# Resequencing per-bank work on four engines, and dropping two DMA guards, in a mixer-and-experts kernel

### What does this kernel compute?

```python
# x (8, 1024, 256) f32; 4 mixers, 2 of them for each token; 8 experts, one for each of the 8 batches
def block(x):
    z = layernorm(x)
    logits = z @ gate_W;  comb = softmax over the top 2 of 4 logits
    g, v, d = z @ Wg[m] + bg[m], z @ Wv[m] + bv[m], z @ Wd[m] + bd[m]     # for each mixer m
    h = linear_scan(sigmoid(g) * tanh(v), decay=0.001 + 0.998 * sigmoid(d))   # along the sequence
    x = x + layernorm(sum over m of comb[m] * h[m])
    u = layernorm(x);  z = layernorm(u) * ln_g + ln_b
    probs = softmax(batchnorm(mean over tokens of z) @ Wr + br);  e = argmax(probs)
    y = (relu(z @ W_down[e] + b_down[e]) @ W_up[e] + b_up[e]) * probs[e]
    return x + layernorm(y)
```

### What was edited?

It moves work between bank numbers on ScalarE and TensorE, and between planes on VectorE, in the first, the steady and the last batch. It also takes out the guards by which the transposing DMAs waited for `plane_added[1]`, and the addition of plane 2 waited for both transposes. No instruction that computes is added or removed. The diff, each part cut to the changed lines and their neighbours:

```diff
@@ -391,8 +391,6 @@
...
                 for a, split, moved in ((0, x_split_hi, xh_moved), (1, x_split_lo, xl_moved)):
-                    sp.wait_ge(plane_added[1], 16 * nx.n)
-                    sp.sem_inc(split_seen, 1)
                     sp.wait_ge(split, done(nx) - C)
@@ -472,11 +470,6 @@
...
-                if p == 2 and not bt.cut:
-                    pool.wait_ge(xh_moved, 16 * bt.n + 16)
-                    pool.sem_inc(add_go, 1)
-                    pool.wait_ge(xl_moved, 16 * bt.n + 16)
-                    pool.sem_inc(add_go, 1)
                 pool.wait_ge(weighed, PLANES * bt.n + PLANES * (c or 0) + p + 3)
@@ -663,20 +656,19 @@
                         high_matrix(0, VALUE)
...
                         high_x(bt, 1)
-                    if i == 3:
+                    if i == 2:
                         high_gate_weights()
-                    if i == 6:
+                    if i == 4:
                         mixer_high(2)
-                    if i == 7:
+                        mixer_high(3)
+                    if i == 5:
                         shares(bt)
-                        mixer_high(3)
-                    if i == 21:
+                    if i == 22:
                         normalise_x(nx, tiles(0))
-                    if i == 25:
                         normalise_x(nx, tiles(1))
...
                         high_rows_x(nx, 0)
-                    if i == 30:
+                    if i == 27:
                         high_rows_x(nx, 1)
@@ -691,9 +683,8 @@
                         high_u(pv, 0)
...
                         high_u(pv, 1)
-                    if i == 23:
+                    if i == 24:
                         normalise_x(nx, tiles(0))
-                    if i == 24:
                         router_sigmoids(pv)
@@ -707,19 +698,16 @@
                         high_h(pv, 0)
...
                         high_h(pv, 1)
-                    if i == 43:
+                    if i == 44:
+                        shares(nx)
+                    if i == 45:
                         act.wait_ge(xh_moved, 16 * nx.n)
...
                         act.wait_ge(y_scaled, pv.n + 1)
-                        scale_rows(pv, (0, 1), normed)
-                    if i == 44:
-                        shares(nx)
-                        scale_rows(pv, (2, 3), normed)
-                    if i == 45:
-                        scale_rows(pv, (4, 5), normed)
-                    if i == 46:
-                        scale_rows(pv, (6, 7), normed)
+                        scale_rows(pv, (0, 1, 2), normed)
                     evacuate(bt, i, bank, False)
+                scale_rows(pv, (3, 4, 5), normed)
+                scale_rows(pv, (6, 7), normed)
@@ -727,18 +715,17 @@
                         normalise_t(pv, tiles(0))
...
                         normalise_t(pv, tiles(1))
+                    if i == 14:
                         high_u(pv, 0)
-                    if i == 15:
                         high_u(pv, 1)
-                    if i == 17:
+                    if i == 21:
                         router_sigmoids(pv)
-                    if i == 23:
+                    if i == 24:
                         hidden_part(pv, 0)
-                    if i == 24:
                         hidden_part(pv, 1)
-                    if i == 25:
+                    if i == 26:
                         high_h(pv, 0)
-                    if i == 27:
+                    if i == 28:
                         high_h(pv, 1)
@@ -757,8 +744,9 @@
                         scale_rows(pv, (6,), late_rows)
...
                         scale_rows(pv, (7,), late_rows)
+                    if i == 47:
+                        normalise_first_t(bt)
                     evacuate(bt, i, bank, False)
-                normalise_first_t(bt)
                 high_u(bt, 0)
@@ -1028,8 +1016,8 @@
             low_matrix(0, DECAY)
...
             x_moments(first, 1)
+            copy_vecs()
             low_x(first, 0)
-            copy_vecs()
             low_matrix(0, VALUE)
@@ -1106,33 +1094,33 @@
                 prep = linker(prep_link, 0)
...
                 mixer_low(1)
+                prepare_down(prep, 0)
                 set_ones()
...
                 mixer_low(2)
+                copy_weights(bt, True)
                 mixer_low(3)
-                copy_weights(bt, True)
+                prepare_router(prep)
+                prepare_down(prep, 1)
                 prepare_up_biases(prep)
-                prepare_router(prep)
-                prepare_down(prep, 0)
                 multiply(bt, pcs[0])
...
                 scan(bt, pcs[1])
+                scale_x(nx)
                 weigh(bt, pcs[1])
-                scale_x(nx)
-                prepare_down(prep, 1)
                 multiply(bt, pcs[2])
...
                 weigh(bt, pcs[2])
-                prepare_hidden_biases(prep)
                 multiply(bt, pcs[3])
...
                 low_rows_x(nx)
+                prepare_hidden_biases(prep)
                 rank_mixers(nx)
@@ -1146,8 +1134,8 @@
                 weigh(bt, pcs[6])
...
                 scan(bt, pcs[7])
+                copy_weights(nx, False)
                 weigh(bt, pcs[7])
-                copy_weights(nx, False)
@@ -1157,8 +1145,8 @@
                 weigh(bt, pcs[0])
...
                 t_moments(pv)
+                scale_t(pv)
                 x_moments(nx)
-                scale_t(pv)
                 multiply(bt, pcs[1])
@@ -1168,9 +1156,9 @@
                 weigh(bt, pcs[2])
...
                 route_logits(pv)
-                route_pick(pv)
                 multiply(bt, pcs[3])
                 scan(bt, pcs[3])
+                route_pick(pv)
                 weigh(bt, pcs[3])
@@ -1185,14 +1173,14 @@
                 y_moments(pv)
...
                 scale_y(pv)
+                weights_of(nx)
                 multiply(bt, pcs[6])
...
                 weigh(bt, pcs[6])
-                weights_of(nx)
-                copy_weights(nx, False)
                 multiply(bt, pcs[7])
...
                 weigh(bt, pcs[7])
+                copy_weights(nx, False)
                 finish(pv)
@@ -1210,10 +1198,10 @@
                 multiply(bt, pcs[2])
...
                 weigh(bt, pcs[2])
+                low_u(pv)
                 multiply(bt, pcs[3])
...
                 weigh(bt, pcs[3])
-                low_u(pv)
                 route_logits(pv)
@@ -1222,10 +1210,10 @@
                 multiply(bt, pcs[5])
...
                 weigh(bt, pcs[5])
+                join_h(pv, 0)
                 multiply(bt, pcs[6])
...
                 weigh(bt, pcs[6])
-                join_h(pv, 0)
                 join_h(pv, 1)
@@ -1248,10 +1236,10 @@
                 weigh(bt, pcs[11])
...
                 t_moments(bt, 0)
+                scale_t(bt, 0)
                 multiply(bt, pcs[12])
...
                 weigh(bt, pcs[12])
-                scale_t(bt, 0)
                 multiply(bt, pcs[13])
@@ -1262,16 +1250,16 @@
                 scan(bt, pcs[15])
...
                 a_moments(bt, 1)
+                low_u(bt, 0)
                 residual(bt, 1)
...
                 normalise("t", t_rows(bt), t_scaled, u_ready, bt, 1)
-                low_u(bt, 0)
+                route_logits(bt)
+                finish_late(pv, None)
                 low_u(bt, 1)
-                route_logits(bt)
+                join_h(bt, 0)
                 route_pick(bt)
-                finish_late(pv, None)
-                join_h(bt, 0)
                 join_h(bt, 1)
@@ -1436,15 +1424,15 @@
                 for i, bank in enumerate(banks(bt)):
...
                         turn_vecs()
-                    if i == 1:
+                    if i == 2:
                         turn_x(bt, 1)
-                    if i == 5:
+                    if i == 6:
                         first_gates(bt)
...
                         turn_weights(bt)
-                    if i == 15:
+                    if i == 21:
                         hidden_bias()
-                    if i == 38:
+                    if i == 36:
                         pe.wait_ge(experts_ready, 6)
@@ -1456,34 +1444,34 @@
                         turn_planes(pv, (4, 5, 6, 7))
...
                         turn_u(pv)
-                    if i == 23:
+                    if i == 26:
                         route(pv)
-                    if i == 28:
+                    if i == 29:
                         down(pv)
-                    if i == 38:
+                    if i == 40:
                         up(pv)
-                    if i == 39:
                         gates(nx)
...
                 for i, bank in enumerate(banks(bt)):
-                    if i == 2:
+                    if i == 3:
                         turn_planes(pv, (4, 5, 6, 7))
+                    if i == 15:
+                        turn_u(pv)
                     if i == 16:
-                        turn_u(pv)
-                    if i == 19:
                         route(pv)
```

(5 more changed lines are left out.)

### Where does the old version spend its time?

The page is one execution under the profiler, slowest core; times in us unless marked ns, Lnnn a source line. Parts: engine busy times, 40 slices in busy tenths (PEclk is TensorE's granted clock), DMA queues, the critical chain, the costliest instruction groups (busy, mean ns, idle before and its releaser), DMA issues. The chain is left out here.

```text
span 684.1 us, 10311 instructions
## 1 busy us (share of the span) xinstructions
PE 611.7 (89%) x3259; PEld 314.6 (46%) x3259; DVE 588.0 (86%) x1096; ACT 460.6 (67%) x789; POOL 102.3 (15%) x103
## 2 busy tenths in 40 slices
PE   2989999999999989999999989999999998999342
PEld 1454454445544545445544544445544553545321
DVE  6699599998899978998899978998999988869766
ACT  3627755896579665896579665996579666667313
POOL 2002011301121101301121101201121102212101
PEclk9979999999999999999999999999999999999755
DMA  8651637053713635053813745153713742301112
GB/s 225 148 185 32 154 61 241 21 111 75 261 49 63 130 137 180 17 110 71 266 43 69 129 134 177 27 108 63 270 40 73 124 165 84 58 15 32 31 60 74
DMA packets 74914, 73.77 MB, mean 108 GB/s; under 512 B 36166, under 2 KB 66154, under 8 KB 74858
## 3 DMA queue, kind: packets, MB, share of 16 engines
q1 hardware_dynamic: 69676, 56.30, 28.7%
q0 software_dynamic: 5184, 16.78, 13.2%
HBM read 38.85 MB, written 8.52 MB: 69 GB/s over the span
## 5 line engine op out<-in xcount | busy, mean ns | idle before, releaser
L1344 PE MATMUL ps_main<-xh,w_hi 128*128 128x512 f16 x768 | 293.2, 382 | 9.7 <-issue 5.6
L1344 PE MATMUL ps_main<-xh,w_lo 128*128 128x512 f16 x768 | 293.2, 382 | 0.0
L1344 PE MATMUL ps_main<-xl,w_hi 128*128 128x512 f16 x768 | 293.1, 382 | 0.0
L896 DVE TENSOR_TENSOR_SCAN hid<-decay_s,hid 128x1024 f32<-128x1024 f32 (+1 forms) x64 | 138.2, 2159 | 6.6
L581 ACT ACTIVATE hid<-ps_main,vecs 128x512 f32<-128x512 f32 x128 | 88.9, 695 | 66.9 <-PE ps_main L1344 66.2
L581 ACT ACTIVATE decay_s<-ps_main,vecs 128x512 f32<-128x512 f32 x128 | 89.0, 696 | 59.6 <-PE ps_main L1344 58.3
L1344 PEld LDWEIGHTS ps_main<-xh,w_hi 128*128 128x128 f16 x768 | 76.2, 99 | 99.0 <-issue 8.2
L1344 PEld LDWEIGHTS ps_main<-xl,w_hi 128*128 128x128 f16 x768 | 75.5, 98 | 92.0 <-issue 2.4
L581 ACT ACTIVATE gate_s<-ps_main,vecs 128x512 f32<-128x512 f32 x128 | 88.6, 692 | 40.3 <-PE ps_main L1344 39.1
L1344 PEld LDWEIGHTS ps_main<-xh,w_lo 128*128 128x128 f16 x768 | 75.5, 98 | 85.8 <-issue 1.7
L914 DVE TENSOR_TENSOR hid<-gate_s,hid 128x1024 f32<-128x1024 f32 (+1 forms) x72 | 79.5, 1104 | 6.5 <-ACT hid L581 6.0
(11 more groups left out here) (139 smaller groups left out, 592.7 us busy)
## 6 DMA issues: line engine op xcount, KB each, us to landing
comb_all<-comb_dram SPq DMA_DIRECT2D x32, 512.0 KB, 5.0
hid<-hid POOLq DMA_DIRECT2D x28, 512.0 KB, 4.6
x_in<-in_L_attn_x SPq DMA_DIRECT2D x16, 512.0 KB, 7.6
resid<-in_L_attn_x SPq DMA_DIRECT2D x8, 1024.0 KB, 6.3
out<-resid SPq DMA_DIRECT2D x7, 1024.0 KB, 5.5
hid<-hid POOLq DMA_DIRECT2D x8, 256.0 KB, 3.3
expert<-experts SPq DMA_DIRECT2D x8, 192.5 KB, 2.2
w_stage<-in_L_attn_Wg SPq DMA_DIRECT2D x4, 256.0 KB, 3.9
```

Of the source, the lines that this page charges most:

```text
L896: dve.tensor_tensor_scan(states(pc), staged(decay_s, pc, pc.c), states(pc), start, ALU.mult, ALU.add).then_inc(scanned, 1)
L1344: ins = pe.matmul(ps_main[:, i % BANKS], w[:, 3 * m + kind, k, half * P:(half + 1) * P], v[:, bt.par, span(c), k], start=(n == 0), stop=(n ...
```

### How long did it take before?

| | |
|---|---|
| median of 3 runs | 685.93 us (685.49 to 686.73) |
| profiled execution | 685.93 us, span 684.1 us |
| TensorE products, busy | 611.7 us (89%) |
| VectorE, busy | 588.0 us (86%) |
| ScalarE, busy | 460.6 us (67%) |
| GpSimd, busy | 102.3 us (15%) |
| window 140 to 620 us: TensorE busy in each 80 us | 77.58, 75.08, 78.12, 75.47, 78.16, 75.27 |
| same windows: VectorE busy | 73.46, 70.47, 73.31, 70.91, 73.41, 65.45 |
| window 28 to 31 us: TensorE busy, share of the DMA engines | 1.36 of 3.00 us, 0.33 |
| window 620 to 640 us: VectorE busy | 19.13 of 20.00 us |

### Faster or slower?

Change in run time: +1.0%.

The changed kernel takes 692.98 us (median of 4 runs, 691.83 to 695.04); the kernel before takes 686.16 us in the same comparison (685.49 to 686.73). The ratio is 1.0103, with a 95% interval of 1.0074 to 1.0133. 682.6 us was forecast.

A forecast was written before the change was run, and what follows sets the result against it. TensorE was taken to bound the kernel, with VectorE and single transfers carrying the tail. From 685.9 us, first batch -0.5, steady batches -4.5 and tail +1.7 gave 682.6 us, range 677.5 to 688.

The forecast's parts named there:

- The last batch, forecast to be almost untouched up to its tail: Last batch: only its tail got a term, about +1.7 us, from late additions, the last bank and earlier scale_t.
- VectorE now waits for root_t in place, which its slack takes up.: Steady batches: VectorE's wait of about 1.6 us a batch for root_t was claimed to be absorbed by its slack.
- 0.5 us for this and the last bank together: Tail: the last bank behind turn_u and the earlier scale_t were to cost some 0.5 us more.
- Waits for u_split and for the expert mostly go,: Steady batches: later route and down mostly remove waits of 2.9 and 2.2 us; about -4.5 us in all there.
- Scaling rows after the last bank takes away the wait for gate_s.: Steady batches: scaling rows after the last bank was to remove TensorE's 2.1 us wait for gate_s.
- The first batch: First batch: moving hidden-bias products from bank 15 to 21 removes the 2.09 us z_wr wait; net -0.5 us.
- The wait for mixer 3's load: First batch: ScalarE converts mixers 2 and 3 before reading bank 4, costing TensorE about 1.5 us.
- the small products would run at half clock again: First batch: the 6.05 us of small products stay, and probably the half clock behind them.
- The late additions ahead of low_u: Tail: eight late additions ahead of the second half's low_u no longer fit the expert's load, costing about 1.2 us.
- The removed guards only let the additions start earlier, off the path.: Steady batches: removing guards only lets plane additions start earlier, off the path; no separate size given.

### Why was the prediction wrong?

The slowdown of 6.8 us has two main causes, each shown by putting one thing back: the new order of the last batch, and one scaling of VectorE (`scale_t`) moved in the steady batches. Stretches are timed in the traces from one power that GpSimd computes to another; each batch has one for its a, its t and its y statistics. By them the last batch lost 5.3 us and the steady scaling 6.1 us; the rest of the steady batches gained 3.7 us and the first batch 1.25 us. The 3.7 us are not the saving that was forecast: two stalls of TensorE at the loop's jumps, 5.6 us in the kernel before, are absent from every trace of the new steady order, and without them its other moves lose 1.9 us.

**The last batch, forecast to be almost untouched up to its tail.** The sum had no term for what comes before its tail. With the last batch alone put back the kernel took 687.33 us instead of 692.98 us, a ratio to the kernel before of 1.0020 (0.9992 to 1.0048) instead of 1.0103 (1.0074 to 1.0133), so 0.8% or 5.7 us. In the traces the stretch from batch 7's power for a to the end was 124.37 us, 119.11 us before, and 117.41 us with the old order; across all kernels it was 117.3 to 119.1 us with the old last batch and 123.5 to 124.7 us with the whole new one. The stretch from t to y in it grew by 3.52 us (37.47 to 40.99): 1.53 us ahead of down, 0.52 us between down and up, the expert's two products, and 1.47 us from up on. The last batch has the expert's work of the batch before on the critical path: VectorE cannot take the y statistics before sigmoids, down, hidden rows, joins and up are through, and TensorE stands at bank 29 until up has its input. The change moves down, the first reading of the hidden rows and both high parts of h one bank later. Putting these four back, on top of the router's sigmoids, took 1.80 us from that stretch (40.24 to 38.44). A wait of 2.79 us before up went with a fall of TensorE's granted clock; the changed kernel's timeline and its window from 608 to 612 us (busy time of each engine, then granted clock) show it:

```profile
608.96 0.28 PE L1391 MATMUL ps_aux<-expert,up_in 128*128 128x256 f16 x1 [2.79 <-DVE up_in L964]
```

```profile
608.00:612.00 4.00, 3.04 (x16) 2.22 (x17) 0.91 (x1) 0.00 (x0) 0.00 (x0) 0.65 0.00 0
```

The clock was 1.00 up to 609 us and 0.50, the 1.2 GHz level, from 610 to 612 us, and up took 3.43 us instead of 1.96 us as in a run where it stayed at 1.00. That is the 1.5 us from up on. The router's sigmoids, moved from bank 17 to 21, look like the culprit, since VectorE waits 3.62 us for them; putting them back alone brought 0.75 us in that stretch (691.22 us timed), because VectorE then waited 4.44 us for the hidden rows. With the sigmoids and these four put back, 0.97 us of the growth was left, all of it ahead of down. There TensorE stands 4.25 us for the normalised rows, which it transposes one bank earlier than before, and the transposes take 3.62 us at half clock; in the kernel before it stood 2.05 us for gate_s and they took 2.61 us. Which of the moves behind this costs the 0.97 us was not tried.

**"VectorE now waits for root_t in place, which its slack takes up."** This is the step that failed, and in the steady batches it is the second main cause, as large as the first. scale_t now stands ahead of the x statistics, so VectorE idles 1.88 us for the power that GpSimd computes, once a batch. VectorE has free time in a batch, but not there: behind it come the low parts of u, the router's logits, the sigmoids and the expert's load, and down on TensorE waits for that load. Before, the x statistics filled the time in which GpSimd computes the power. With scale_t of the steady batches put back alone the kernel took 686.39 us instead of 692.98 us (ratio to the kernel before 1.0043, 1.0014 to 1.0073, so 0.6% or 4.1 us less by the ratios), and the six steady batches 452.63 us instead of 458.72 us. The same one line moved on the kernel before made it 697.65 us (ratio 1.0191, 1.0136 to 1.0245), with TensorE's wait for the expert up from 2.2 to 10.5 us; part of that loss comes from the granted clock, which fell behind the two stalls at the loop's jumps to a mean of 0.73 and 0.72 over 4 us, where it stayed at 1.00 before. In the last batch the same move, ahead of plane 12, made it 4.55 us instead of 3.22 us from the power to that plane's addition, and 3.23 us with scale_t put back. A loss further on is not shown: from that power for t to the next for a, a kernel with the early scale_t took 15.04 us and one with it put back 15.14 us. The sum had 0.5 us for this and the last bank together.

**"Waits for u_split and for the expert mostly go," -4.5 us in the steady batches.** Without the early scale_t the two waits did mostly go (none for u_split, 0.6 us for the expert in all), and the six batches took 452.63 us against 456.33 us. That this is near the forecast is luck: the 3.7 us are less than the two stalls of 5.6 us that only the kernel before has, and a batch without a stall took 75.6 us against 75.2 us before. In place of the two waits stand 4.3 us for gate_s and 1.2 us for hid. With the early scale_t, the expert still held TensorE for 3.1 us, and ScalarE stood 1.1 us at the sigmoids ahead of bank 24 for logits that came late, which TensorE felt as a new wait of 1.1 to 1.2 us for gate_s at bank 27. Moving only the sigmoids behind bank 26 turned this into 1.8 us for the expert; a pair of batches stayed at 153.5 us. Net, the steady batches lost 2.39 us.

**"Scaling rows after the last bank takes away the wait for gate_s."** That 2.1 us wait stood once, in the last batch (at 579.10 us), not at the batch boundaries, so it was never there to be won; in the changed last batch the 4.25 us wait for the normalised rows stands there. Five rows scaled in one go (2.38 us) stand behind the last bank on ScalarE, and TensorE has a new wait at the batch boundaries, 0.58 us at four of five and 1.16 us at the other; that the scaling causes it was not tried.

**The first batch.** Forecast -0.5 us, seen -1.25 us in one pair of traces, with 105.8 to 109.6 us up to batch 1's power for a in kernels that share the new first batch and 107.6 to 108.7 us in three with the old one: too scattered to judge. The wait for mixer 3's load (3.66 us in place of 1.64 us for comb; 2.2 to 4.3 us over all traces of the new first batch) was foreseen; that the small products would run at half clock again was not borne out, in this trace they ran at 1.00, took 3.71 us instead of 6.05 us, and the clock fell to 0.66 in the 5 us behind them.

**The late additions ahead of low_u** delayed down in the tail by 1.1 us (TensorE's wait of 5.2 us for u_split against 4.1 us for the expert), close to the forecast 1.2 us. The expert's load has left the chain that ends last, and eight additions of 2.76 us stand in it. The whole stretch behind grew only 0.4 us, as the first six of up's sixteen products then ran at full clock (one every 0.11 us instead of 0.21 us).

**"The removed guards only let the additions start earlier, off the path."** In this order no loss of size shows: the transposes land in 6.9 and 7.8 us instead of 4.6 and 5.7 us and TensorE waited 1.3 us once; but the changed kernel with the guards alone put back was not run. As a statement on the guards it was wrong. With the old steady order and no guards the kernel took 814.12 us (793.21 us in its shortest run), with the guards back 690.95 us. Why the new order escapes, though a transpose there also starts within 0.5 us of an addition, was not tried. The Trainium skill, DMA: Bandwidth & Descriptors, section Issuing engines are not separate DMA queues, says that DMAs from all issuing engines run on the same 16 DMA engines and interleave. By that rule the trace agrees: the transposes of one queue went from 4.6 and 5.0 us to 16.0 and 32.7 us beside the additions of another. The same page, section Rules for kernel authors, says of transposes that corrupt each other: "A transpose next to ordinary DMAs needs nothing". That is a rule on the data; for the time, this measurement shows that in one order it needs a guard.

### What carries over to other kernels?

Free time of an engine is not slack at every place of its order: before an instruction is moved ahead of independent work, look at what it waits for and at the chain behind it, since that other work may be what hides the wait (1.9 us once a batch on VectorE, 6.1 us over six batches). The last batch, where a chain of small steps sets the end, needs its own schedule and its own term in the sum. A semaphore wait that costs the busiest engine nothing may be what keeps two DMA streams apart: test it alone before it goes.

### What did the runs show of the hardware that was not expected?

Two transposing DMAs of a batch, in flight with accumulating DMAs between SBUF tiles, took 16.0 and 32.7 us from issue to landing instead of 4.6 and 5.0 us, and the additions 15.5 instead of 4.5 us (medians without and with guards). TensorE stood still at some loop boundaries for 2.2 to 3.2 us with no releaser in the profile: in all five traces with the old steady order at one or both of the two jumps back, in six with the new one at none. With the same old steady order the six batches took 456.33 us with two such stalls and 454.30 us with one. Part of the new order's loss is hidden by their absence:

```profile
249.57 0.39 PE L1344 MATMUL ps_main<-xh,w_hi 128*128 128x512 f16 x1 [2.97 <-issue]
```

Its cause is open. The same up products took 1.96 us in one kernel and 3.43 us in another, behind waits of 2.40 and 2.79 us: the granted clock stayed at 1.00 in the first and fell to 0.50 in the second. Behind the same wait of 2.79 or 2.80 us it fell from the first product on in another kernel, and only after the eighth in a third.
